# A two-layer graph network on one core: the second layer's projection split over four column groups, and two small writes moved from VectorE to ScalarE

**Profile.** One profiled execution on the slowest core, in us unless ns is written; L12 is line 12 of the kernel. 1 busy time (PEld: TensorE's weight loads), 2 busy tenths in 40 slices (PEclk: granted clock), 3 DMA queues, 4 the chain that ended last, 5 costly groups with the idle time before them and its releaser, 6 DMA issues.

```text
span 3198.8 us, 112293 instructions
## 1 busy us (share of the span) xinstructions
PE 3075.6 (96%) x44682; PEld 2741.8 (86%) x44682; DVE 2687.4 (84%) x4152; ACT 779.6 (24%) x1648; POOL 2333.2 (73%) x2461
## 2 busy tenths in 40 slices
PE   2999999999999999999699999999999999999998
PEld 2888888888888888888589989898988988999997
DVE  7777777777777777777589999999999999999996
ACT  2000000000000000000343434343433343333442
POOL 6777777777777777777477777777777777777774
PEclk9999999999999999999699999999999999999998
DMA  4111111111111111111233333333333333333232
GB/s 141 32 28 29 29 28 28 29 29 29 29 29 29 29 28 28 28 29 31 74 61 59 56 59 57 59 56 59 57 59 55 60 57 59 55 60 59 56 65 47
DMA packets 217720, 151.05 MB, mean 47 GB/s; under 512 B 121592, under 2 KB 198349, under 8 KB 217167
## 3 DMA queue, kind: packets, MB, share of 16 engines
q1 hardware_dynamic: 137999, 100.77, 12.7%
q0 software_dynamic: 78592, 40.40, 12.0%
q10 hardware_dynamic: 576, 2.40, 0.2%
HBM read 135.13 MB, written 8.22 MB: 45 GB/s over the span
## 4 chain that ended last, share of the span: by engine, by line
PE 75%; DVE 14%; issue 7%; DVEq 2%; ACT 1%; DMA 0%; ACTq 0%
PE ps L625 51%; PE ps L651 10%; PE ps L682 8%; DVE blocks L946 4%; PE ps L664 3%; DVE scratch L955 3%; DVE room L1025 2%; PE ps L638 2%; DVE dots L996 1%; DVE xg L960 1%; DVE squares L993 1%; PE ps L588 1%; DVEq L1038 1%; DVE squares L1033 1%; DVE coef L1006 1%
## 5 line engine op out<-in xcount | busy, mean ns | idle before, releaser
L553 POOL DMA_INDIRECT xg<-h_table,idx x2456 | 2322.4, 946 | 829.2 <-issue 712.9
L625 PE MATMUL ps<-h,blocks 128*128 128x448 f32 x9380 | 2048.3, 372 | 40.3 <-DVE blocks L946 37.2
L625 PEld LDWEIGHTS ps<-h,blocks 128*128 128x128 f32 x9380 | 1725.9, 188 | 202.6 <-issue 27.7
L946 DVE TENSOR_TENSOR blocks<-scratch,ps 128x896 fp32r<-128x896 int16 x670 | 722.2, 1078 | 16.6 <-issue 9.2
L1025 DVE TENSOR_TENSOR room<-coef,ps 128x756 f32<-128x756 f32 (+1 forms) x522 | 648.7, 1284 | 5.0 <-DVE ps L966 0.2
L955 DVE SCALAR_TENSOR_TENSOR scratch<-ramp_sb,scratch,ps 128x448 f32<-128x448 f32 x670 | 452.1, 675 | 172.7 <-PE ps L625 170.5
L819 ACT ACTIVATE p_left<-ps 32x168 f32<-32x168 f32 (+1 forms) x262 | 78.6, 300 | 1774.4 <-PE ps L682 1763.9
L682 PEld LDWEIGHTS ps<-room,xg 128*32 128x32 f32 x25008 | 370.6, 110 | 86.3 <-issue 75.5
L682 PE MATMUL ps<-room,xg 128*32 128x28 f32 (+3 forms) x25008 | 431.1, 209 | 14.0 <-issue 9.4
L960 DVE TENSOR_REDUCE xg<-scratch 128x32 f32<-128x448 f32 x670 | 415.5, 620 | 24.4
L651 PEld LDWEIGHTS ps<-w_sb,p_left 128*84 128x84 f32 (+1 forms) x2610 | 243.6, 153 | 28.0 <-ACT p_left L820 3.5
(11 more groups left out here) (102 smaller groups left out, 837.3 us busy)
## 6 DMA issues: line engine op xcount, KB each, us to landing
xg<-h_table,idx POOLq DMA_INDIRECT x2456
rows_b<-typ_short SPq DMA_DIRECT2D x130, 258.0 KB
scratch<-q_short SPq DMA_DIRECT2D x260, 96.0 KB
rows_b<-dst_short SPq DMA_DIRECT2D x130, 126.0 KB
coef<-in_edge_dram SPq DMA_DIRECT2D x130, 54.0 KB
att_tab<-p_table SPq DMA_DIRECT2D x393, 8.1 KB
p_table<-room SPq DMA_DIRECT2D x8, 297.0 KB, 3.6
X<-in_x_dram SPq DMA_DIRECT2D x7, 224.0 KB, 4.9
```

Of the source, the lines that this page charges most:

```text
L553: pool.indirect_dma_start(xg[:, g.q, t - g.s * J, :], None, h_table[n], bass.IndirectOffsetOnAxis(ap=idx[:, t:t + 1], axis=0)).then_inc(L. ...
L625: last = pe.matmul(found_ps[b], blocks[:, b, c, :], h_2[:, a, c], start=(c == 0 and a == 0), stop=(c == NCH - 1 and a == 1))
L946: dve.tensor_tensor(blocks[:, b], q_b[:, g.b, i, :].unsqueeze(1).broadcast_to([P, NCH, P]), block_ps.unsqueeze(2).broadcast_to([P, NCH, P] ...
```

**Timings so far.**

| | us |
|---|---|
| median of 3 runs | 3202.84 (3200.29 to 3203.24) |
| the profiled execution, its own time | 3200.61 |
| its span in the profile | 3198.8 |
| PE busy (matmul) | 3075.6 (96%) |
| DVE busy | 2687.4 (84%) |
| POOL busy | 2333.2 (73%) |
| ACT busy | 779.6 (24%) |

**Computes.**

```python
h = jnp.maximum(_layernorm(x, axis=-1), 0.0)
x = x + _L0_gnn_ref(h, edge_index, edge_weight1, edge_attr_3, edge_attr_5, L0_gnn_W)
h = jnp.maximum(_layernorm(x, axis=-1), 0.0)
x = x + _L1_gnn_ref(h, ..., src, dst, edge_type_86)

# in _L1_gnn_ref
x = h[src]
y = h[dst]
c = w_comp[etype]                                  # 16 coefficients per edge
msg = jnp.einsum('eb,ebo->eo', c, jnp.einsum('ei,bio->ebo', x, weight))
x_hat = x @ A1_w.T + A1_b
y_hat = y @ A2_w.T + A2_b + rel_emb[etype]
a = jnp.tanh(jax.nn.relu(jnp.sum(x_hat * y_hat, axis=-1) / scale))
nei = jax.ops.segment_sum(a[:, None] * msg, dst, num_segments=N)
curr = h[src[last_e]] @ self_loop_weight           # last_e: last edge of each node
return jax.nn.relu(jnp.where((in_deg > 0)[:, None], nei + curr, 0))
```

**Patch.** Layer 1's projection is turned round: the weights (128x32, one chunk c at a time) are stationary and G moves (both halves at once, 168 columns). Chunks 0 to 3 go to column groups of their own, and chunk 4 is added in column group 0. That leaves four partial sums oT, transposed, one over the other on the 128 partitions. ScalarE copies oT to SBUF, and after the step's last find_rows TensorE multiplies oT (stationary, 128x84 per half) by four stacked unit matrices (128x32), which sums the quarters and turns the result. Layer 0 keeps project. In both layers ScalarE instead of VectorE writes R, as two Abs activations (one per half) and one Relu, and in layer 1 it writes the last-edge coefficient as well. copy_o moves to the end of ScalarE's step. VectorE builds the unit matrices once at the start.

```diff
+                def project_in_quarters(g):
+                    hh, w = g.halves()
+                    pe.wait_ge(L.G_set, g.order())
+                    wait(pe, L.oT_set, g.order() - 1)
+                    wait(pe, L.added, g.order() - 1)
+                    for c in range(cq):
+                        rows, q = (P, c) if c < MQ else (F, 0)
+                        last = pe.matmul(oT_ps[q * F:(q + 1) * F, 0:hh * w], weights[0:rows, c, :], G_sb[0:rows, c, 0:hh, 0:w],
+                                         start=(c < MQ), stop=(c > 0), tile_position=(0, q * F))
                     last.then_inc(L.projected, 1)
+
+                def sum_quarters(g):
+                    hh, w = g.halves()
+                    pe.wait_ge(L.oT_set, g.order())
+                    wait(pe, L.o_set, g.order() - 1)
+                    pe.nop().then_inc(L.turn_go, 1)
+                    for h in range(hh):
+                        last = pe.matmul(o_ps[0:w, h, 0:no], oT_sb[:, h, 0:w], four_units[:], start=True, stop=True)
+                    last.then_inc(L.turned, 1)
...
                     find_rows(tiles[0:1])
-                    if gs[2]:
+                    if n == 0 and gs[2]:
                         project(gs[2])
+                    if n == 1 and gs[2]:
+                        project_in_quarters(gs[2])
                     find_rows(tiles[1:])
+                    if n == 1 and gs[2]:
+                        sum_quarters(gs[2])
                     if n == 1 and gs[0]:
                         attention_rows(gs[0])
...
+                def last_edges(g):
+                    b, nj = g.b, g.nj
+                    tiles = slice(FULL * J, T) if g.tail else bass.ds(g.s * J, J)
+                    wait(act, L.Z_set, g.order() * 2 - 4)
+                    act.activation(coef1[:, b, 0:nj, NBASE], last_all[:, tiles], ACT.Copy).then_inc(L.last_set, 1)
+
+                def placing(g):
+                    hh, w = g.halves()
+                    wait(act, L.placed, g.order() - 2)
+                    for h in range(hh):
+                        at = place[0:w, FULL, h:h + 1] if g.tail else place[0:w, bass.ds(g.s, 1), h]
+                        act.activation(R[0:w, g.b, h, :], iota_row[0:w, :], ACT.Abs, bias=at, scale=-1.0)\
+                           .then_inc(L.off_set, 3 - hh)
+                    act.wait_ge(L.off_set, g.order() * 2)
+                    act.activation(R[0:w, g.b, 0:hh, :], R[0:w, g.b, 0:hh, :], ACT.Relu, bias=1.0, scale=-1.0).then_inc(L.R_set, 1)
+
+                def copy_oT(g):
+                    hh, w = g.halves()
+                    act.wait_ge(L.projected, g.order())
+                    wait(act, L.turned, g.order() - 1)
+                    act.activation(oT_sb[:, 0:hh, 0:w], oT_ps[:, 0:hh * w].rearrange("p (h w) -> p h w", h=hh),
+                                   ACT.Copy).then_inc(L.oT_set, 1)
...
                         copy_G(gs[2])
                     if n == 1 and gs[0]:
                         one_hots(gs[0])
+                    if n == 1 and gs[2]:
+                        copy_oT(gs[2])
+                    if n == 1 and gs[1]:
+                        attention(gs[1])
+                    if n == 1 and gs[0]:
+                        last_edges(gs[0])
+                    if gs[1]:
+                        placing(gs[1])
                     if gs[2]:
                         copy_o(gs[2])
-                    if n == 1 and gs[1]:
-                        attention(gs[1])
...
-                    wait(dve, L.Z_set, g.order() * 2 - 4)
-                    one = iota_ps[:, 1:2]
-                    dve.tensor_tensor(coef1[:, b, 0:nj, NBASE], tiles(last_all, g), one.broadcast_to([P, nj]), ALU.mult)\
-                       .then_inc(L.last_set, 1)
...
-                    wait(dve, L.placed, o - 2)
-                    at = place[0:w, FULL, 0:hh] if g.tail else place[0:w, bass.ds(g.s, 1), :].rearrange("p a h -> p (a h)")
-                    dve.tensor_tensor(R[0:w, b, 0:hh, :], at.unsqueeze(2).broadcast_to([w, hh, P]),
-                                      iota_ps[0:w].unsqueeze(1).broadcast_to([w, hh, P]), ALU.is_equal)\
-                       .then_inc(L.R_set, 1)
...
+            dve.tensor_tensor(two_units[:], ident[:, 0:2 * F], ident[:, 2 * F:P], ALU.add).then_inc(units_set, 1)
+            dve.wait_ge(units_set, 1)
+            dve.tensor_tensor(four_units[:], two_units[:, 0:F], two_units[:, F:2 * F], ALU.add).then_inc(units_set, 1)
```

More of the change, by code:

```diff
@@ L215, in build @@
         ex_ps = ps[:, 2:4, :]
-        o_ps = ps[0:HW, 4, 0:4 * F].rearrange("p (h o) -> p h o", h=2)
-        win_ps = ps[0:3 * F, 4, 4 * F:4 * F + P]
+        oT_ps = ps[:, 4, 0:2 * HW]
+        o_ps = ps[0:HW, 4, 2 * HW:2 * HW + 4 * F].rearrange("p (h o) -> p h o", h=2)
+        win_ps = ps[0:3 * F, 4, 2 * HW + 4 * F:2 * HW + 4 * F + P]
         found_ps = [ps[:, 5 + b, 0:MC * F].rearrange("p (f m) -> p f m", f=F) for b in range(2)]
@@ L231, in build @@
         ident = sb("ident", [P, P])
+        two_units = sb("two_units", [P, 2 * F])
+        four_units = sb("four_units", [P, F])
         zero = sb("zero", [P, 3 * KA], BF16)
@@ L309, in build @@
         G_sb = flat[:, 0:at].rearrange("p (c h w) -> p c h w", c=CQ[1], h=2)
-        o_sb = flat[0:HW, at:at + 4 * F].rearrange("p (h o) -> p h o", h=2)
-        at += 4 * F
+        oT_sb = flat[:, at:at + 2 * HW].rearrange("p (h w) -> p h w", h=2)
+        o_sb = flat[0:HW, at + 2 * HW:at + 2 * HW + 4 * F].rearrange("p (h o) -> p h o", h=2)
+        at += 2 * HW + 4 * F
         one_hot = flat[:, at:at + J * P // 2].bitcast(BF16).rearrange("p (j e) -> p j e", e=P)
@@ L331, in build @@
         ident_set, w0_set, relb_set = sem("ident_set"), sem("w0_set"), sem("relb_set")
+        units_set = sem("units_set")
         rel_left_set, rel_3_set = sem("rel_left_set"), sem("rel_3_set")
@@ L377, in __init__ @@
                 self.Z_set = sem(f"Z_set{n}")
+                self.off_set = sem(f"off_set{n}")
                 self.R_set = sem(f"R_set{n}")
@@ L381, in __init__ @@
                 self.projected = sem(f"projected{n}")
+                self.oT_set = sem(f"oT_set{n}")
+                self.turned = sem(f"turned{n}")
                 self.o_set = sem(f"o_set{n}")
@@ L652, in project @@
                                              start=(c == 0), stop=(c == cq - 1))
-                    last.then_inc(L.projected, 1)
+                    last.then_inc(L.turned, 1)
[8 more added lines that the diff above has]
+                                         start=(c < MQ), stop=(c > 0), tile_position=(0, q * F))
+                    last.then_inc(L.projected, 1)
+                def sum_quarters(g):
[5 more added lines that the diff above has]
+                        last = pe.matmul(o_ps[0:w, h, 0:no], oT_sb[:, h, 0:w], four_units[:], start=True, stop=True)
+                    last.then_inc(L.turned, 1)
                 def place_rows(g):
@@ L726, in _ @@
             pe.wait_ge(split_set, NCH)
+            pe.wait_ge(units_set, 2)
             edge_sums(0)
@@ L815, in copy_G @@
                     act.wait_ge(L.summed, g.order())
-                    wait(act, L.projected, g.order() - 1)
+                    wait(act, L.turned, g.order() - 1)
                     bank = G_ps[:, 0:hh, 0:cq * HW].rearrange("p h (c w) -> p h c w", c=cq)
@@ L820, in copy_G @@
                     act.activation(to[:, :, 0:cq - 1, :], bank[:, :, 0:cq - 1, 0:w], ACT.Copy).then_inc(L.G_set, 1)
+                def copy_oT(g):
+                    hh, w = g.halves()
+                    act.wait_ge(L.projected, g.order())
+                    wait(act, L.turned, g.order() - 1)
+                    act.activation(oT_sb[:, 0:hh, 0:w], oT_ps[:, 0:hh * w].rearrange("p (h w) -> p h w", h=hh),
+                                   ACT.Copy).then_inc(L.oT_set, 1)
                 def copy_o(g):
                     hh, w = g.halves()
-                    act.wait_ge(L.projected, g.order())
+                    act.wait_ge(L.turned, g.order())
                     wait(act, L.placed, g.order() - 1)
@@ L832, in step @@
                         one_hots(gs[0])
+                    if n == 1 and gs[2]:
[6 more added lines that the diff above has]
+                        placing(gs[1])
                     if gs[2]:
                         copy_o(gs[2])
-                    if n == 1 and gs[1]:
-                        attention(gs[1])
                 def one_pass(k):
-                    if n == 1 and not isinstance(k, int):
+                    if not isinstance(k, int):
                         act.wait_ge(L.moved_on, k * (2 + 2 * n))
@@ L867, in _ @@
             act.dma_start(typ_short.rearrange("(p t) -> p t", t=T), typ_16).then_inc(short_stored, 16)
+            act.wait_ge(high_set, NCH)
+            act.wait_ge(consts_in, 16)
+            act.wait_ge(windows_set, 11)
             edge_copies(0)
@@ L873, in _ @@
             split_rows(1)
+            act.wait_ge(high_set, 2 * NCH)
```

(19 more changed lines are left out.)

**Effect.** New time over old: 0.9891, so faster.

The kernel took 3166.49 us (median of 4 runs, 3166.25 to 3167.80) against 3201.57 us before (median of 4 runs, 3200.19 to 3203.24): ratio 0.9891, 95% interval 0.9878 to 0.9903, or 35 us less. The profiled execution's span fell from 3198.8 to 3164.6 us.

| stretch | before, us | after, us | difference |
|---|---|---|---|
| start to layer 1's first gather | 1570.10 | 1571.04 | +0.9 |
| layer 1, first gather to the end of the last | 1592.8 | 1559.6 | -33.2 |
| from there to the end | 35.9 | 33.9 | -2.0 |

What follows compares the result with a forecast made beforehand. The prediction took TensorE to set layer 1's pace before and GpSimd's gathers to limit it after: 27 us from layer 1 and 2 us from layer 0, 3203 - 29 = 3174 us, range 3164 to 3190.

Steps and rivals of the forecast that it cites:

- The end point: Whole kernel: 3174 us, since in layer 1 GpSimd's gathers become the limit and can give only 32 us.
- TensorE's saving: Layer 1, projection: TensorE saves 0.65 to 0.85 us a step, 80 to 105 us over some 122 steps.
- 27 of the 32 us: Layer 1: 1144 gathers at 1.249 us need 1429 us instead of 1461; 27 us of that gain was counted.
- The 2 us that I counted for layer 0: Layer 0: a gain of 2 us, where only 10.4 us of waits for TensorE exist.
- ScalarE's copy of oT would bring no new wait: Layer 1: ScalarE is free for the copy when the one-hots end; the turn comes only after another 3.03 us.
- TensorE runs without gaps and sets the pace: Layer 1 before the change: TensorE is the limiting engine, with GpSimd's gathers close behind.
- VectorE doesn't hold this back: Layer 1: VectorE loses 0.58 us of work a step, so it doesn't limit the gain from TensorE.
- The rival, a lower clock: Part of layer 1: slightly idle TensorE gets a lower clock, costing more than 29 us, ending near 3215 us; slower 0.06.

**Why the prediction was right, and where its reasons were not.**

**The main cause.** The kernel became 35 us faster because layer 1 was held by TensorE and VectorE together, and the change took work off both, until the gathers on GpSimd, which had been about 2% behind, set the pace: from the first to the last gather layer 1 took 1592.8 us before and 1559.6 after, which is the gathers' own pace of 1.249 us each. Taking the time off one of the two alone gave less. With only the projection in quarters the kernel gained 9 us and layer 1 was held largely by VectorE; with only the two writes moved to ScalarE it gained 22 us and TensorE, busy 999.15 of 1000 us, held layer 1 alone; with both it gained 35.

**The end point: right.** I forecast that most of TensorE's saving couldn't be had, since at layer 0's pace of one gather per 1.249 us GpSimd had only 32 us to give. After the change the pace is 1.249 us, GpSimd's waits for TensorE have fallen from 58.3 to 1.2 us, and 18 more gathers in the changed kernel cost 20.0 us, although they took finding work off TensorE and VectorE. The kernel before with the same 18 tiles moved came within 2 us of it: under the gathers' limit the new projection and the two moves together gain 2 us. I had counted 27 of the 32 us, a discount with no row behind it, and the 32 us were those of the 1144 gathers between 1640 and 3100 us alone; the whole of layer 1 gave 33.2, and what follows the last gather another 2.0. The 2 us that I counted for layer 0 didn't come: layer 1's first gather started 0.9 us later than before.

**TensorE's saving: right in size.** I forecast 0.65 to 0.85 us a step (my terms, 1.79 less 0.36 for the turn and 0.6 to 0.8 for the weight chunks, give 0.63 to 0.83); the time fell from 1.79 us for the projection to 0.82 us for the chunks and 0.25 for the turn, by 0.72 us. The chunks took 0.82 us instead of 0.6 to 0.8, because the fifth, alone in its column group, takes as long (0.40 us) as the other four together (0.42 us), and the turn took 0.11 us less than I counted. That ScalarE's copy of oT would bring no new wait held: TensorE's waits in layer 1 after the change name none for it.

**"TensorE runs without gaps and sets the pace": this step failed.** I read it from a stretch of the chain of some ten microseconds in which every piece was TensorE's. From 1640 to 3060 us, nearly all of layer 1, the same view gives TensorE 53%, and nearly all of the rest is VectorE and the "issue" between its instructions. Had TensorE set the pace, the projection alone would have brought nearly all of the gain; it brought 9 us, TensorE waited 48.5 us for VectorE's blocks and products, and TensorE's share of the chain fell to about a quarter. With 18 us more TensorE work the kernel before became only 8 us slower.

**"VectorE doesn't hold this back": right only because of the two moves.** I took the 0.58 us a step off VectorE as an aside; by itself it brought more (22 us) than the new projection by itself (9 us). With the moves alone, TensorE went from 985.86 busy us in 1000 to 999.15 and layer 1 from 1592.8 to 1573.3 us. So the three engines had limits within 27 us of each other: GpSimd 1560 us, TensorE with the old projection 1573, and VectorE with its old load at most 1586 (what layer 1 took with the projection alone, where TensorE was still part of the chain). Layer 1 took 1593 before, more than any single one. That TensorE and VectorE wait for each other in turns is what the mixed chain suggests; how the last 6 us arise (1592.8 against 1586.4) I haven't shown. A direct test, more VectorE work in the kernel before, was spoiled by its size: the added write cost 0.04 us a step, and its 7 us fit both theories.

**The rival, a lower clock: didn't come.** I had feared that TensorE, with a little idle time in each step, would be granted a lower clock, for an end near 3215 us, a price with no row behind it. Its granted clock was 1.00, the higher of its two levels, in both stretches of layer 1 after the change (1620 to 2620 and 2620 to 3060 us).

**Why the busy share misled.** TensorE was busy 985.9 of 1000 us before and 981.6 after (1620 to 2620 us), though 0.72 us of its step of some 12 us had gone; the weight loads fell from 897.1 to 834.1 us. For judging how close a kernel is to roofline, the Trainium skill, "Perfetto Trace Analysis", note at the head of the page, calls matmul busy time a bad metric because matmuls are pipelined, and names the weight loads' busy share among the better ones. This trace agrees on the matmul busy time. The fall of the weight loads doesn't measure idle time here: the projection's own loads, the turn's included, fell by 128 us (218.2 to 90.0, 1640 to 3060 us), more than the weight loads of all matmuls together (99.5 us, 1620 to 3060 us).

**What to carry to other kernels.**

Read the chain of waits over the whole stage that a change acts in before saying which engine sets its pace: a short stretch can show one engine where the stage has two in turn. Where engines are within 2% of each other, price each one's own limit (here 1593 us in all, against at most 1586 for VectorE, 1573 for TensorE and 1560 for GpSimd), and expect relief of one alone to stop at the next. A cheap proof of the limiting engine is to shift work between engines: 18 tiles moved to GpSimd made the kernel slower after the change and faster before it.

**What the runs showed of the hardware.**

- A second write on VectorE, beside a like one and with nothing waiting for it, cost far less than its busy time: 0.17 us busy added 0.04 us to the step. Taking the last-edge write out of the step shortened the stretch by about its busy time: from the score to the pick it was in the mean 0.70 us in the kernel before and 0.51 us in the changed kernel (1640 to 3060 us). The price of a small instruction is the change in the distance between its neighbours, not its row.
- Four 128x32 chunks with 168 moving columns, in four column groups, held TensorE 0.42 us, and one 32x32 chunk with as many columns 0.40 us until the next matmuls began: the shorter contraction saved next to nothing, and the column groups, if one 128x32 chunk alone takes as long (no run shows it), nearly a factor of four.
